# Eight experts, two per token: rows sorted by expert into 128-row tiles instead of every expert over every token

### What does this kernel compute?

```python
def _L1_ffn_ref(x, router_w, router_b, W1, b1, W2, b2):
    logits = jnp.einsum('bsd,de->bse', x, router_w) + router_b
    topk_scores, topk_idx = jax.lax.top_k(logits, TOP_K)          # TOP_K = 2
    topk_gates = jax.nn.softmax(topk_scores, axis=-1)
    onehot = jax.nn.one_hot(topk_idx, NUM_EXPERTS, dtype=x.dtype) # 8
    combine = jnp.einsum('bsk,bske->bse', topk_gates, onehot)
    ...
    def expert_step(acc, params):
        w1, bb1, w2, bb2, c = params
        h = jax.nn.relu(jnp.einsum('bsd,df->bsf', x, w1) + bb1)   # 512 wide
        y = jnp.einsum('bsf,fd->bsd', h, w2) + bb2
        return (acc + y * c[..., None], None)
...
x = x + _L1_ffn_ref(_layernorm(x, axis=-1), L1_ffn_router_w, ...)
```

### Which lines change?

The 2048 tokens are worked in three groups: batch 0, batches 1 and 2, batch 3. For each group, VectorE and a small bf16 count on TensorE give each token's two rows in a table that is sorted by expert, with each expert's rows rounded up to a whole number of 128-row tiles. GpSimd scatters the normalised rows to these places in DRAM (one indirect DMA for 128 rows and one of the two choices, 32 in all). There are 2 x 4 tiles for each batch of a group and 7 more for rounding: 15, 23 and 15, so 53 tiles in all. For each tile, SyncE loads the 128 rows and the W1 and b1 of the tile's expert (128 x 516 float32, from an address read out of a table; a ring of 4), TensorE transposes the rows, expands and contracts them (W2 stays in SBUF and is read at an address from a table), VectorE copies the result out of PSUM and SyncE stores it to DRAM. Rows without a token are zero, filled during the stage before. When a group is stored, GpSimd gathers each token's two rows back (32 indirect DMAs) and VectorE adds them to X with the gates. The b2 term is added for each batch as before. The loops over batches are unrolled.

```diff
+    NG = len(MOE_GROUPS)
+    TILES = [(g, i) for g in range(NG) for i in range(moe_tiles(g))]
+    RING, YR, GR = 4, 3, 2 * TB
+    UP = FC * P + FC
...
+                def load_weights(n):
+                    g, i = TILES[n]
+                    if i == 0:
+                        sp.wait_ge(tables_ready, g + 1)
+                    at = sp.value_load(up_from[0:1, n:n + 1], min_val=0, max_val=(E - 1) * UP)
+                    if n >= RING:
+                        sp.wait_ge(h_ready, (n - RING + 1) * FC)
+                    sp.dma_start(up[:, n % RING, :], core.dram["L1f_up"][:, bass.ds(at, UP)]).then_inc(loaded[n % RING], 16)
+
+                def load_tokens(n):
+                    g, i = TILES[n]
+                    if i == 0:
+                        sp.wait_ge(scattered[g], 2 * 16 * len(TOKENS[g]))
+                    sp.dma_start(x_slot[:, n % RING, :],
+                                 core.slots[g][i * P:(i + 1) * P, :]).then_inc(loaded[n % RING], 16)
+
+                def store(n):
+                    g, i = TILES[n]
+                    sp.wait_ge(y_ready, n + 1)
+                    sp.dma_start(core.slots_out[g][i * P:(i + 1) * P, :],
+                                 y_slot[:, n % YR, :]).then_inc(stored[n % YR], 16)
+
+                for n in range(RING):
+                    load_weights(n)
+                for n in range(N + RING):
+                    if n < N:
+                        if n >= RING:
+                            load_weights(n)
+                        load_tokens(n)
+                    if n >= RING:
+                        store(n - RING)
+                wait_stored(sp, N - 1)
...
+                    for t in TOKENS[g]:
+                        for k in range(2):
+                            pool.indirect_dma_start(
+                                out=core.slots[g][:, :],
+                                out_offset=bass.IndirectOffsetOnAxis(ap=row_idx[:, k, t:t + 1], axis=0),
+                                in_=xn[:, t, :], in_offset=None).then_inc(scattered[g], 16)
+                for g in range(NG):
+                    wait_stored(pool, FIRST[g + 1] - 1)
+                    for t in TOKENS[g]:
+                        if t >= GR:
+                            pool.wait_ge(combined, 2 * (t - GR + 1))
+                        for k in range(2):
+                            pool.indirect_dma_start(
+                                out=y_back[:, t % GR, k, :], out_offset=None, in_=core.slots_out[g][:, :],
+                                in_offset=bass.IndirectOffsetOnAxis(ap=row_idx[:, k, t:t + 1], axis=0),
+                            ).then_inc(gathered[t % GR], 16)
...
+                def rectify(n):
+                    if n >= 2:
+                        act.wait_ge(y_done, n - 1)
+                    act.wait_ge(h_done, n + 1)
+                    for f in range(FC):
+                        act.activation(hT[:, n % 2, f, :], psH[:, n % 2, f * P:(f + 1) * P], ACT.Relu,
+                                       bias=up[:, n % RING, FC * P + f:FC * P + f + 1]).then_inc(h_ready, 1)
...
+                for n in range(N):
+                    if n + 1 < N:
+                        copy_slot(n + 1)
+                    rectify(n)
...
+                def turn_slot(n):
+                    pe.wait_ge(loaded[n % RING], 32 * (n // RING + 1))
+                    if n >= 2:
+                        pe.wait_ge(xts_ready, n - 1)
+                    pe.transpose(psX[:, n % 2, 0:P], x_slot[:, n % RING, :], core.ident).then_inc(x_turned, 1)
+
+                def expand(n):
+                    pe.wait_ge(xts_ready, n + 1)
...
                     for f in range(FC):
-                        pe.matmul(psH[:, f, :], w["W1"][:, e % E, f * P:(f + 1) * P], tokens[:, :],
-                                  start=True, stop=True).then_inc(h_done, 1)
+                        last = pe.matmul(psH[:, n % 2, f * P:(f + 1) * P], up[:, n % RING, f * P:(f + 1) * P],
+                                         xT_slot[:, n % 2, :], start=True, stop=True)
+                    last.then_inc(h_done, 1)
+
+                def contract(n, at):
+                    pe.wait_ge(h_ready, (n + 1) * FC)
...
+                    for f in range(FC):
+                        last = pe.matmul(psY[:, n % 2, 0:P], hT[:, n % 2, f, :], down[:, bass.ds(at + f * P, P)],
+                                         start=f == 0, stop=f == FC - 1)
+                    last.then_inc(y_done, 1)
...
                 route(0)
+                count(0)
+                for b in range(1, B):
+                    route(b)
+                count(1)
+                turn_slot(0)
+                at = {}
+                for n in range(N + 1):
+                    if n < N:
+                        g, i = TILES[n]
+                        if i == 0:
+                            pe.wait_ge(tables_ready, g + 1)
+                        at[n] = pe.value_load(down_from[0:1, n:n + 1], min_val=0, max_val=(E - 1) * FC * P)
+                    if n + 1 < N:
+                        turn_slot(n + 1)
+                    if n < N:
+                        expand(n)
...
+                    if n >= 1:
+                        contract(n - 1, at[n - 1])
...
+MOE_GROUPS = ((0,), (1, 2), (3,))
+def moe_tiles(g):
+    return 2 * TB * len(MOE_GROUPS[g]) + 7
```

More of the change, by code:

```diff
@@ L126, in __init__ @@
         self.stored = ctx.enter_context(nc.semaphore("stored"))
+        self.slots, self.slots_out = ([nc.dram_tensor(f"L1f_{name}{g}", (moe_tiles(g) * P, D), F32, kind="Internal").ap()
+                                       for g in range(len(MOE_GROUPS))] for name in ("slots", "slots_out"))
+        self.slots_zeroed = ctx.enter_context(nc.semaphore("slots_zeroed"))
+        self.zero_fills = 0
         self.n_loads = {}
@@ L683, in sem @@
             return core.semaphore(ctx, "L1f_" + name)
-        ln = LayerNorm(nc, ctx, "L1f_ln", core)
+        lns = [LayerNorm(nc, ctx, f"L1f_ln{b}", core) for b in range(B)]
         w = core.w["L1f"]
[L687 to L694, removed]
@@ L706, in layer1_ffn @@
[L706 to L711, removed]
@@ L712, in layer1_ffn @@
-        with nc.Block() as block:
+        up_at = IN_ARENA["L1f", "W1"]
+        up = core.arena[:, up_at:up_at + RING * UP].rearrange("p (r c) -> p r c", r=RING)
+        down = w["W2"].rearrange("p e f d -> p (e f d)")
+        xn = sb("xn", [P, NT, D])
+        xT = sb("xT", [P, 2, S])
+        logits = sb("logits", [P, NT, E])
+        hit = sb("hit", [P, NT, E])
+        chosen = sb("chosen", [P, 2, NT, E])
+        both = sb("both", [P, NT + NG, E], BF16)
+        before = sb("before", [P, P], BF16)
@@ new lines, in layer1_ffn @@
+        ones = sb("ones", [P, P], BF16)
+        best = sb("best", [P, 2, NT])
+        place = sb("place", [P, NT])
+        whole = sb("whole", [P, E], mybir.dt.int32)
+        width = sb("width", [P, E])
+        ends = sb("ends", [P, E])
+        past = sb("past", [P, E])
+        spot = sb("spot", [P, MOST, E])
+        picked = sb("picked", [P, 2, MOST, E])
+        row = sb("row", [P, 2, NT])
+        row_idx = sb("row_idx", [P, 2, NT], U32)
+        passed = sb("passed", [1, N, E])
+        expert = sb("expert", [1, N])
@@ new lines, in layer1_ffn @@
+        up_from = sb("up_from", [1, N], mybir.dt.int32)
+        down_from = sb("down_from", [1, N], mybir.dt.int32)
+        e21 = sb("e21", [P, NT])
+        g1 = sb("g1", [P, NT])
+        g2 = sb("g2", [P, NT])
+        weighed = sb("weighed", [P, 2, NT, E])
+        gates = sb("gates", [P, NT, E])
+        gatesT = sb("gatesT", [E, S])
+        x_slot = sb("x_slot", [P, RING, D])
+        xT_slot = sb("xT_slot", [P, 2, P])
+        hT = sb("hT", [P, 2, FC, P])
+        y_slot = sb("y_slot", [P, YR, D])
@@ new lines, in layer1_ffn, with span, wait_stored @@
+        scattered = [core.ctx.enter_context(nc.semaphore(f"L1f_scattered{g}")) for g in range(NG)]
+        loaded = [sem(f"loaded{r}") for r in range(RING)]
+        stored = [sem(f"stored{r}") for r in range(YR)]
+        gathered = [core.ctx.enter_context(nc.semaphore(f"L1f_gathered{r}")) for r in range(GR)]
+        group_of = {b: g for g, bs in enumerate(MOE_GROUPS) for b in bs}
+        def span(g):
+            return slice(TOKENS[g][0], TOKENS[g][-1] + 1)
+        def wait_stored(eng, last):
+            for r in range(YR):
+                uses = (last - r) // YR + 1
+                if uses > 0:
+                    eng.wait_ge(stored[r], 16 * uses)
@@ new lines, in combine_steps, with _ @@
+        def combine_steps():
+            at = {}
+            for g in range(NG):
+                for k, t in enumerate(TOKENS[g][::2]):
+                    at.setdefault(FIRST[g + 1] + COMBINE_AFTER + k, []).append(t)
+            return at
+        combining = combine_steps()
+        with nc.Block() as block:
+            @block.sync
+            def _(sp):
+                def load_weights(n):
[27 more added lines that the diff above has]
```

(215 more changed lines are left out.)

152 lines of the change are left out of this document (53 added, 99 removed).

### Where does the old version spend its time?

The page is one execution under the profiler, slowest core; times in us unless marked ns, Lnnn a source line. Parts: engine busy times, 40 slices in busy tenths (PEclk is TensorE's granted clock), DMA queues, the critical chain, the costliest instruction groups (busy, mean ns, idle before and its releaser), DMA issues. The chain is left out here.

```text
span 1950.9 us, 31448 instructions
## 1 busy us (share of the span) xinstructions
PE 1587.9 (81%) x10993; PEld 1098.9 (56%) x10993; DVE 1068.3 (55%) x3114; ACT 852.0 (44%) x1711; POOL 308.2 (16%) x492
## 2 busy tenths in 40 slices
PE   2878885989988899699999999899997436865288
PEld 1445552656665666566666666577774215652277
DVE  3656655887767775254545454322225964346743
ACT  0556663665665654356565655233342202321110
POOL 1222223433323331000000000000000410002030
PEclk8799997999999989899999999899998757885589
DMA  4232212000000000300000000000003000020110
GB/s 124 81 109 70 72 35 95 20 20 20 21 11 10 21 20 1 130 1 1 0 0 0 0 0 0 1 1 0 0 0 129 0 1 1 1 50 16 33 33 23
DMA packets 30271, 56.21 MB, mean 29 GB/s; under 512 B 4646, under 2 KB 25424, under 8 KB 28112
## 3 DMA queue, kind: packets, MB, share of 16 engines
q1 hardware_dynamic: 29392, 53.18, 9.3%
q0 software_dynamic: 768, 1.57, 0.3%
HBM read 38.37 MB, written 8.91 MB: 24 GB/s over the span
## 5 line engine op out<-in xcount | busy, mean ns | idle before, releaser
L1318 DVE TENSOR_REDUCE L0a_neg_max<-L0a_psA 128x1 f32<-128x512 f32 (+3 forms) x256 | 109.1, 484 | 76.9 <-PE L0a_psA L1146 73.5
L732 ACT ACTIVATE L1f_hT<-L1f_psH,w_L1f_b 128x512 f32<-128x512 f32 x132 | 89.4, 687 | 123.2 <-PE L1f_psH L769 123.2
L778 PEld LDWEIGHTS L1f_psY<-arena,L1f_hT 128*128 128x128 f32 x1024 | 119.1, 192 | 13.5 <-issue 13.4
L882 DVE SCALAR_TENSOR_TENSOR X<-L1f_psY,L1f_gates,X 128x128 f32 x128 | 36.0, 344 | 164.6 <-PE L1f_psY L778 164.6
L778 PE MATMUL L1f_psY<-arena,L1f_hT 128*128 128x128 f32 x1024 | 119.5, 275 | 0.0
L1117 ACT ACTIVATE arena<-L0a_psB 128x512 f32<-128x512 f32 (+1 forms) x192 | 90.7, 525 | 56.7 <-PE L0a_psB L1171 56.6
L2088 PE MATMUL L0f_psR<-arena,L0f_hT 128*128 128x512 f32 x192 | 101.9, 629 | 14.1 <-ACT L0f_hT L1962 11.1
L769 PE MATMUL L1f_psH<-L1f_xT,arena 128*128 128x512 f32 x224 | 104.9, 612 | 2.4 <-DVE L1f_xT L866 2.4
L1902 POOL TENSOR_TENSOR L0f_qk<-L0f_qk,L0f_part 128x512 f32<-128x512 f32 x64 | 81.1, 1267 | 149.0 <-DVE L0f_part L2170 149.0
L1493 ACT ACTIVATE L1a_probs<-L1a_psS,L1a_neg_max 128x512 f32<-128x512 f32 (+3 forms) x128 | 67.1, 527 | 67.2 <-DVE L1a_neg_max L1694 67.2
L1143 PE MATMUL L0a_psA<-L0a_k_stack,L0a_q_stack 96*128 96x512 bf16 (+3 forms) x256 | 68.2, 318 | 32.5 <-DMA L0a_k_stack<-L0a_k_rows 22.5
(11 more groups left out here) (500 smaller groups left out, 3817.8 us busy)
## 6 DMA issues: line engine op xcount, KB each, us to landing
arena<-in_L3f_gate_up SPq DMA_DIRECT2D x4, 1536.0 KB, 11.5
L0a_q_rows<-L0a_parts SPq DMA_DIRECT2D x36, 128.0 KB, 2.6
L0a_q_stack<-L0a_q_rows SPq DMA_DIRECT2D x48, 96.0 KB
L0a_k_stack<-L0a_k_rows SPq DMA_DIRECT2D x48, 96.0 KB
L0f_v_over<-L0f_v SPq DMA_DIRECT2D x8, 520.0 KB, 5.8
arena<-in_L1f_W SPq DMA_DIRECT2D x2, 2048.0 KB
L0f_v_over<-L0f_v SPq DMA_DIRECT2D x8, 390.0 KB, 3.8
arena<-in_L1a_qkv SPq DMA_DIRECT2D x1, 3072.0 KB, 10.4
```

What stands on the lines that cost most here:

```text
L732: act.activation(hT[:, e % 2, f, :], psH[:, f, :], ACT.Relu, bias=w["b1"][:, e % E * FC + f:e % E * FC + f + 1]).then_inc(h_ready, 1)
L778: last = pe.matmul(psY[:, e % 2, t * P:(t + 1) * P], hT[:, e % 2, f, t * P:(t + 1) * P], w["W2"][:, e, f, :], start=f == 0, stop=f == FC - 1)
L1318: last = dve.tensor_reduce(neg_max[:, n % 2, i:i + 1], psA[:, m % 2, at:at + (i + 1) * P], AX, ALU.max, negate=True)
```

### What were the times without the change?

| | |
|---|---|
| median of 3 runs | 1960.07 us (1953.29 to 1960.49) |
| profiled execution: its time, its span | 1952.67 us, 1950.9 us |
| busy share of the span: TensorE, VectorE, ScalarE, GpSimd | 81%, 55%, 44%, 16% |
| first work of this stage, its last work | 1221.4 us, 1487.5 us |
| mean DMA rate over the span | 29 GB/s |

### What was expected?

TensorE was taken as the bound before; afterwards a load-store loop of 2.5 us a tile. First tile 1253 + loop 133 + end 16 = 1402 us, 85 us less than 1487.5: predicted 1875 us, 1842 to 1915.

### What happened to the run time?

The kernel now needs 3.7% less time.

The kernel with the change took 1887.24 us, the median of 4 runs (1882.00 to 1887.92), beside 1959.25 us for the kernel before, now the median of 4: a ratio of 0.9627, 95% interval 0.9606 to 0.9648. That is 72 us less. The profiled execution took 1882.00 us with a span of 1879.9 us.

The account below looks back on a forecast made before the run.

Parts of the forecast that it names:

- The main cause: TensorE in the expert stage: 53 tiles of about 2.0 us, 106 us in all, replace some 235 us of expert matmuls.
- The loop that was to set this pace: SyncE's ring of four: load of tile n+1 stands behind store of tile n-4; three tiles take about 7.5 us, 133 in all.
- The forecast's way to a slower kernel: Waits for loads and addresses keep TensorE's clock low; 4.4 us a tile, ending near 1502 us, 1975 us; slower: chance 0.04.
- The terms that were counted: Head after routing (about 1231 us): choosing, counting, placing 7 us; eight scatters 10 us; their landing and token load 5 us.
- The step that failed: Start of the tile loop: after scatters, their landing and the token load, the first tile starts near 1253 us.
- The end: After the last tile: store, eight gathers, their landing and the sums add about 16 us.
- the forecast stage: Changed stage ends near 1253 + 133 + 16 = 1402 us, where it ended at 1487.5: 85 us less.

### Why was the prediction right, and where it was not?

The prediction was 1875 us, 1842 to 1915, faster with a chance of 0.94. Measured were 1887.24 us, 72 us faster than before where 84 to 85 were forecast.

**The main cause held: the kernel is faster because TensorE has less work.** The forecast said that 32 expert passes of about 7.3 us, some 235 us of TensorE, give way to 53 tiles of about 2.0 us. The trace has 1.9 us a tile, 101 us. The loop over experts, 247.9 us with TensorE busy for 246.5 of them, gave way to a loop over tiles of 135.3 us, while the rest of the stage grew by 41 us. With each tile's matmuls done twice and all else kept, the stage took 69.4 us more and nearly the whole gain was gone (1952.0 us).

**A tile takes 2.55 us, near the forecast 2.5. The loop that was to set this pace is there, but it is one limit of several, and the average agrees partly by chance.** The forecast had a load stand behind an earlier tile's store on SyncE, so that a loop over three tiles, of issues, landing, matmuls and copy, takes 7.5 us. The trace of the changed kernel has such rounds. This one goes from a tile's store to the loads that stand behind it, the transpose that waits for them, the expand and contract that stand behind that transpose on TensorE, and the store of the third tile after the first:

```profile
1338.78 0.43 SPq L791 DMA_DIRECT2D L1f_slots_out<-L1f_y_slot  x1
1339.94 0.34 SPq L779 DMA_DIRECT2D arena<-in_L1f_up  x1
1340.32 0.45 SPq L785 DMA_DIRECT2D L1f_x_slot<-L1f_slots  x1
1343.79 0.33 PE L910 MATMUL L1f_psX<-const_f,L1f_x_slot 128*128 128x128 f32 x1 [0.81 <-DMA L1f_x_slot<-L1f_slots]
1343.95 1.06 PE L917 MATMUL L1f_psH<-L1f_xT_slot,arena 128*128 128x128 f32 x8
1344.86 1.06 PE L926 MATMUL L1f_psY<-arena,L1f_hT 128*128 x8
1346.27 0.32 SPq L791 DMA_DIRECT2D L1f_slots_out<-L1f_y_slot  x1
```

It takes 7.49 us, and seven rounds in a row, from 1338.78 to 1387.55 us, took 6.97 on average: 2.32 us a tile. In each of them the transpose started within 0.05 us of the landing of its loads, by the semaphore updates, and the store within 0.05 us of the end of the copy. But the first 16 tiles took 2.76 us each, as two things came on top there: a lower clock, and behind it a stretch in which TensorE itself was never idle (1289 to 1307 us, with the b2 terms among the tiles).

What the forecast did not have is how close other limits stand behind this loop. With stores issued two tiles later and six result buffers, the loop over tiles lost only 4.7 of its 135.3 us: the first 16 tiles took 6.2 us less, the 36 behind them kept their pace (2.35 us after 2.37), and the end took 2.0 more. A load also waits until the Relu of the tile four before has freed its place in the ring of four; SyncE waited for that 14 times in place of once, 7.1 us more. A deeper ring was not tried. SyncE itself needs 2.02 us a tile for three issues (0.34 to 0.43 us each) and a table read (0.73 us with its register work), more than TensorE's 1.9.

The Trainium skill, "Trainium Kernel Development and Optimization", Key Constraints, says that issuing DMAs from several engines at once only saves the sequencer's issue time. Here SyncE's issues and address reads are part of every round and, at 2.02 us a tile, a limit close behind it; no run issued from another engine.

With a quarter of the weights' bytes and all the issues the loop was 6.7 us shorter, and with neither bytes nor issues of the later weights 16.2 us shorter. So three quarters of the bytes are worth 6.7 us, and the issues, the address reads and the last quarter together 9.5.

In the first 27 us of the loop TensorE ran at a granted clock of 0.72 to 0.81, after a head at 0.51 in which it was busy for 22.0 of 40.3 us:

```profile
1262.00:1271.00 9.00, 8.90 (x64) 8.52 (x65) 5.41 (x30) 4.57 (x18) 4.37 (x5) 0.72 0.27 72
1271.00:1280.00 9.00, 6.66 (x50) 6.41 (x50) 5.08 (x31) 3.86 (x15) 6.87 (x8) 0.81 0.58 179
1280.00:1289.00 9.00, 6.40 (x44) 6.21 (x44) 1.83 (x10) 3.21 (x12) 6.87 (x8) 0.81 0.61 185
1289.00:1298.00 9.00, 9.00 (x78) 8.46 (x78) 3.20 (x7) 5.37 (x19) 4.87 (x6) 1.00 0.65 191
1298.00:1307.00 9.00, 9.00 (x79) 8.46 (x79) 3.19 (x8) 4.42 (x17) 0.00 (x0) 1.00 0.56 161
```

These stretches of the changed kernel (busy us of TensorE, its weight loads, VectorE, ScalarE, GpSimd, then the clock) put the cost of the lower clock at 5 us at most: 8.90 x 0.28 + 6.66 x 0.19 + 6.40 x 0.19, an estimate, as part of it may have fallen into waits. The forecast's way to a slower kernel, a low clock throughout and 4.4 us a tile, did not come: from 1289 us the clock is 1.00, its upper level, and the ten tiles before that took 2.8 us each. For the 4.4 the forecast showed no working.

The Trainium skill, "Trainium Kernel Development and Optimization", Performance Expectations, calls matmul busy time a bad measure of how near a kernel is to its limit. The trace agrees: in the loop TensorE shows 119.9 us busy of 135.3, so 15.4 idle, and yet with every tile's matmuls done twice 95 us of added work lengthened the loop by only 69.9.

**The first tile started at 1262.3 us, not near 1253.** This is the largest error, 9.3 us. The terms that were counted held: choosing, counting and placing ended at 1239.0 us, the eight scatters at 1249.2, the rows were asked for at 1250.5, and the first tile's loads had landed by 1252.2. The step that failed is that the tile starts when its loads land. What was left out is TensorE's own order: the routing of batches 1 to 3 and the count of the second group stand ahead of the first tile. With that count alone put behind the second tile, the first tile came 3.8 us earlier and the stage was 3.2 us shorter. That the rest is the routing is read from the trace, not tried.

**The end held, the change of stage was forgotten.** Store, eight gathers at 1.25 us, landing and sums took 15.2 us from the last tile (1397.6 to 1412.8) where 16 were forecast. But the next stage began 5.95 us after that, in place of 2.00 before. Clearing 30 semaphores fewer took 2.1 us off, 0.07 each, so the 22 more that the change clears are worth some 1.5 of the 3.95 us; what the rest is stays open.

The account, against the forecast stage: head 8.6 us more when both are counted from the stage's first work, which came 0.7 us later; loop 2.3 more; end 0.8 less; change of stage 4.0 more: 14 us, which is what the trace's gain of 71.4 lacks to the 85 forecast.

### What carries over to other kernels?

When a dense stage is cut into many small routed pieces, count what each piece costs every engine, the issuing queue too: here three DMA issues and one table read per tile were 2.02 us against 1.9 us of matmuls, close behind the 2.32 us of the loop through the loads. A limit that is lifted uncovers the next: with the stores issued two tiles later, the loop over tiles lost only 4.7 of its 135.3 us. A stage that was bound by one engine from end to end also gets a bare head and a bare end, 40 and 21 us here, and the first piece can wait behind preparatory work for later groups on an engine that takes its work in order, as TensorE did here; read that order before adding up the terms. Rounding the rows up to whole tiles made 53 tiles of 32 full ones, so 21 tiles at 2.55 us, about 54 us by this pace, pay for rounding.

### What did the runs show of the hardware?

An address read out of SBUF into a register on SyncE and used for a DMA took 0.73 us of its queue, as much as two issues; of that the table read itself was 0.27 us in the median and the register arithmetic 0.15 us.

Cutting a load from 258 to 64.5 KB did not shorten its issue (0.34 us both times).

In the changed kernel's loop 6 of 150 issues on SyncE took 1.0 to 1.7 us in place of 0.32 to 0.46 (one took 0.72), and with quarter-size loads 7 of 150 took over 1.1 us. The cause was not sought.

An indirect DMA of 128 rows of 512 bytes took GpSimd 1.25 us from one to the next, for scatters and gathers alike; most gathers of the last stage, in the kernel before, came at the same pace.
